# A fused sequence-model layer on eight cores: the down projection gets a PSUM bank of its own, and four instruction orders are replaced

## The edit

`down` accumulates in bank 0, which `build` fills with the pieces of part 1; its first matmul therefore waits for `a_ev` (all six pieces read) and, from chunk 1 on, for the read of the `down` before it. `emptied_6` no longer waits for `f_res`. ScalarE's squares of the result go to `junk`, 512 unused columns of the arena in SBUF, where before they went to bank 0; the wait for `a_ev` moves with the bank from ScalarE to TensorE. All four orders are replaced by new ones. No piece of work is added or left out. The diff, with parts of the four orders left out:

```diff
@@ -154,6 +154,7 @@
         un, state = take(2, P), take(3, P)
         am, tm = take(17 * SUB), take(17 * SUB)
         kg, tri, kd, vt = (take(NBLK, 32) for _ in range(4))
+        junk = take(C)
 
         wdn_flat = wdn[:].rearrange("p k n -> p (k n)")
         late = wdn_flat[:, 0:SPARE].rearrange("p (h t k y) -> p h t k y", h=2, k=3, y=SLOT // 3)
@@ -218,199 +219,199 @@
         def dve_order(begins, steps, phases, radii, fractions, drives, inverse, angles, lead, params, coefs, level, rows_, unpack, scale, normalise, take_, gates, expand, relate, invert, factors, residual, fade, advance, output, attend, hidden, down):
             steps()
             phases()
+            angles(0)
             unpack(0)
-            angles(0)
             radii()
+            scale(0, 0)
+            scale(0, 1)
             fractions()
+            lead(0)
             drives()
             params(0)
-            begins()
-            lead(0)
             coefs(0)
-            scale(0, 0)
+            scale(0, 2)
             level(0, 0)
             level(0, 1)
             level(0, 2)
+            scale(0, 3)
             level(1, 0)
             level(1, 1)
             level(1, 2)
-            scale(0, 1)
-            scale(0, 2)
-            scale(0, 3)
+            unpack(1)
             inverse()
             rows_(0)
...
+            advance(0, 3)
             output(0, 0)
-            advance(0, 3)
+            expand(1, 0)
             level(5, 0)
-            scale(3, 1)
-            expand(1, 0)
             expand(1, 1)
+            level(5, 1)
             output(0, 1)
+            take_(1, 1, 1)
+            expand(1, 2)
             output(0, 2)
-            scale(3, 2)
-            level(5, 1)
+            relate(1, 0)
             level(5, 2)
-            attend(0)
-            expand(1, 2)
-            scale(3, 3)
-            rows_(2)
-            take_(1, 1, 1)
-            relate(1, 0)
-            normalise(2)
             take_(1, 1, 2)
             relate(1, 1)
+            attend(0)
+            scale(3, 3)
             take_(1, 1, 3)
+            rows_(2)
+            relate(1, 2)
             invert(1, 0)
             factors(1, 1)
+            normalise(2)
+            unpack(4)
+            scale(4, 0)
             invert(1, 1)
             hidden(0, 0)
-            relate(1, 2)
             invert(1, 2)
+            residual(1, 0)
+            hidden(0, 1)
             factors(1, 0)
             factors(1, 2)
-            residual(1, 0)
-            hidden(0, 1)
-            unpack(4)
+            hidden(0, 2)
...
             down(0)
+            attend(1)
             expand(2, 0)
             expand(2, 1)
             expand(2, 2)
-            attend(1)
             relate(2, 0)
+            take_(2, 1, 1)
+            take_(2, 1, 2)
+            take_(2, 1, 3)
             relate(2, 1)
-            take_(2, 1, 1)
-            relate(2, 2)
-            take_(2, 1, 2)
             hidden(1, 0)
-            take_(2, 1, 3)
             invert(2, 0)
             invert(2, 1)
             factors(2, 1)
             invert(2, 2)
             factors(2, 0)
+            hidden(1, 1)
+            fade(2, 0)
+            factors(2, 2)
             residual(2, 0)
-            factors(2, 2)
-            fade(2, 0)
-            hidden(1, 1)
             advance(2, 0)
+            relate(2, 2)
+            fade(2, 1)
+            residual(2, 1)
+            advance(2, 1)
+            residual(2, 2)
+            fade(2, 2)
+            advance(2, 2)
+            fade(2, 3)
+            residual(2, 3)
             hidden(1, 2)
-            residual(2, 1)
-            fade(2, 1)
-            advance(2, 1)
-            fade(2, 2)
-            residual(2, 2)
             hidden(1, 3)
-            hidden(1, 4)
-            advance(2, 2)
-            residual(2, 3)
-            fade(2, 3)
-            advance(2, 3)
             output(2, 0)
-            hidden(1, 5)
             output(2, 1)
             output(2, 2)
+            advance(2, 3)
+            attend(2)
+            hidden(1, 4)
+            hidden(1, 5)
             down(1)
-            attend(2)
             hidden(2, 0)
             hidden(2, 1)
             hidden(2, 2)
...
@@ -543,33 +544,33 @@
             down(0)
             keys(2)
             norms(2)
+            attend(1, 0)
+            decays(2, 1)
+            take_(2, 1)
+            attend(1, 1)
+            taken(2, 1)
+            split(2, 0)
             expand(2, 0)
-            attend(1, 0)
-            take_(2, 1)
-            decays(2, 1)
-            attend(1, 1)
-            split(2, 0)
-            taken(2, 1)
-            expand(2, 1)
             hidden(1, 0)
             values(2)
+            hidden(1, 1)
+            expand(2, 1)
+            turned(2)
+            recur(2, 0)
+            split(2, 1)
+            recur(2, 1)
+            hidden(1, 2)
+            recur(2, 2)
             opened(2)
-            hidden(1, 1)
-            turned(2)
-            split(2, 1)
-            hidden(1, 2)
-            recur(2, 0)
             hidden(1, 3)
-            recur(2, 1)
-            hidden(1, 4)
-            recur(2, 2)
             recur(2, 3)
-            hidden(1, 5)
             output(2, 0)
             output(2, 1)
-            down(1)
+            hidden(1, 4)
+            hidden(1, 5)
             attend(2, 0)
             attend(2, 1)
+            down(1)
             hidden(2, 0)
             hidden(2, 1)
             hidden(2, 2)
...
             down(0, 9)
             down(0, 10)
-            values(2, 0)
-            values(2, 1)
-            norms(2)
             attend(1, 0)
             attend(1, 1)
             attend(1, 2)
             attend(1, 3)
+            values(2, 0)
+            norms(2)
+            values(2, 1)
+            values(2, 2)
             spread(2, 1)
-            values(2, 2)
-            products(2)
             values(2, 3)
             second(1)
+            products(2)
             hidden(1, 0, 0)
             hidden(1, 0, 1)
             hidden(1, 0, 2)
             hidden(1, 0, 3)
+            opened(2, 0)
             hidden(1, 1, 0)
-            opened(2, 0)
-            recall(2, 0)
             hidden(1, 1, 1)
             hidden(1, 1, 2)
+            recall(2, 0)
+            opened(2, 1)
             hidden(1, 1, 3)
-            opened(2, 1)
+            down(1, 0)
+            hidden(1, 2, 0)
             opened(2, 2)
             opened(2, 3)
-            hidden(1, 2, 0)
-            down(1, 0)
             hidden(1, 2, 1)
-            down(1, 1)
             hidden(1, 2, 2)
             hidden(1, 2, 3)
             solve(2, 0)
+            gain(2, 0)
             hidden(1, 3, 0)
+            recall(2, 1)
+            down(1, 1)
             down(1, 2)
-            gain(2, 0)
+            hidden(1, 3, 1)
+            solve(2, 1)
             answer(2, 0)
-            recall(2, 1)
-            hidden(1, 3, 1)
+            gain(2, 1)
+            hidden(1, 3, 2)
             down(1, 3)
-            solve(2, 1)
-            hidden(1, 3, 2)
+            recall(2, 2)
+            solve(2, 2)
+            gain(2, 2)
+            answer(2, 1)
+            recall(2, 3)
             hidden(1, 3, 3)
+            solve(2, 3)
             hidden(1, 4, 0)
             hidden(1, 4, 1)
-            gain(2, 1)
+            answer(2, 2)
+            answer(2, 3)
+            down(1, 4)
+            down(1, 5)
+            gain(2, 3)
             hidden(1, 4, 2)
             hidden(1, 4, 3)
-            recall(2, 2)
-            solve(2, 2)
-            answer(2, 1)
-            gain(2, 2)
             hidden(1, 5, 0)
-            down(1, 4)
-            recall(2, 3)
-            hidden(1, 5, 1)
-            down(1, 5)
-            down(1, 6)
-            answer(2, 2)
-            solve(2, 3)
-            down(1, 7)
-            answer(2, 3)
-            gain(2, 3)
-            down(1, 8)
-            down(1, 9)
-            down(1, 10)
             attend(2, 0)
             attend(2, 1)
             attend(2, 2)
             attend(2, 3)
+            down(1, 6)
+            down(1, 7)
+            hidden(1, 5, 1)
+            down(1, 8)
+            down(1, 9)
             second(2)
+            down(1, 10)
             hidden(2, 0, 0)
             hidden(2, 0, 1)
             hidden(2, 0, 2)
@@ -790,19 +791,19 @@
             hidden(2, 2, 3)
             hidden(2, 3, 0)
             hidden(2, 3, 1)
+            down(2, 0)
             hidden(2, 3, 2)
             hidden(2, 3, 3)
             hidden(2, 4, 0)
             hidden(2, 4, 1)
             hidden(2, 4, 2)
+            down(2, 1)
             hidden(2, 4, 3)
-            hidden(2, 5, 0)
-            hidden(2, 5, 1)
-            down(2, 0)
-            down(2, 1)
             down(2, 2)
             down(2, 3)
+            hidden(2, 5, 0)
             down(2, 4)
+            hidden(2, 5, 1)
             down(2, 5)
             down(2, 6)
             down(2, 7)
```

(218 more changed lines are left out.)

68 lines of the change are left out of this document (33 added, 35 removed).

## The computation

```python
# 1. a state-space drive: complex exponentials, summed over 64 modes
h = tok(log_dt, B, inv_A_real, A_imag, x, L=512)
# 2. a gated delta rule, 16 heads, key 16, value 32
n = layernorm(h)
q, k, v, g_out = projections(n)          # 4-tap causal convolution and silu on q, k, v
for t in range(T):
    S = S * exp(g[t]); delta = (v[t] - k[t] @ S) * beta[t]
    S = S + outer(k[t], delta); o[t] = q[t] @ S
o = rmsnorm_per_head(o) * silu(g_out)
h = h + o @ o_w.T
# 3. a feed-forward layer whose weights are unpacked from 4 bits, I = 1408
gate, up = split(layernorm(h) @ w_gu.T)
y = (silu(gate) * up) @ w_down.T
h = h + y / sqrt(mean(y * y) + 1e-6)
```

## The kernel as it stood

| what | value |
|---|---|
| time, median of 2 runs | 332.49 us (330.75 to 334.23) |
| the profiled execution, its own time | 328.88 us |
| its span on the slowest core, core 0 | 327.1 us |
| spans of the eight cores | 321.0 to 327.1 us, granted clock 0.917 to 0.939 |
| busy: PE / DVE / ACT / POOL | 212.2 / 211.5 / 126.8 / 67.2 us |
| 0 to 67 us: DVE busy | 55.36 us |
| 67 to 98 us: DVE busy | 24.16 us |
| 98 to 131 us: PE / DVE busy, clock | 26.78 / 29.70 us, 0.84 |
| 131 to 164 us: PE / DVE busy, clock | 21.09 / 28.49 us, 0.63 |
| 164 to 215 us: PE / DVE busy, clock | 46.43 / 39.04 us, 0.94 |
| 215 to 268 us: PE / DVE busy, clock | 49.52 / 25.76 us, 1.00 |
| 268 to 286 us: PE / DVE busy, clock | 10.62 / 5.79 us, 0.91 |
| 286 to 320 us: PE / DVE busy, clock | 32.67 / 2.39 us, 0.90 |

### Its profile

How to read it: one execution, slowest core, us unless ns; L and a number is a source line. 1 busy time by engine, 2 the same in 40 slices (tenths; PEclk the granted TensorE clock), 3 DMA queues, 4 the chain that set the end, 5 groups by cost and what they waited for, 6 DMA issues and landing times.

```text
span 327.1 us, 9105 instructions; the slowest of 8 cores (321.0 to 327.1 us)
## 1 busy us (share of the span) xinstructions
PE 212.2 (65%) x3760; PEld 173.3 (53%) x3760; DVE 211.5 (65%) x517; ACT 126.8 (39%) x295; POOL 67.2 (21%) x123
## 2 busy tenths in 40 slices
PE   0000011019878598755699998979899996499990
PEld 0000011019867587553388875756887862289940
DVE  5789899856899997899699865654793104201100
ACT  3835211085965548444472141194731103120100
POOL 1888899910000100030110000410000001100000
PEclk9999999999997699655959999999999998959997
DMA  7896001002000000100000052001000000000001
GB/s 135 195 286 159 0 0 45 29 0 49 2 2 2 3 1 4 44 12 2 32 20 2 4 94 58 2 9 27 2 2 2 2 5 13 21 2 0 2 0 32
DMA packets 7401, 10.63 MB, mean 33 GB/s; under 512 B 2240, under 2 KB 4160, under 8 KB 7360
## 3 DMA queue, kind: packets, MB, share of 16 engines
q1 hardware_dynamic: 7360, 10.05, 13.0%
HBM read 9.26 MB, written 0.79 MB: 31 GB/s over the span
## 4 chain that ended last, share of the span: by engine, by line
PE 44%; POOL 18%; issue 17%; DVE 10%; ACT 5%; DMA 2%; SPq 1%; POOLq 0%; DVEq 0%; ACTq 0%
PE ps L1888 25%; PE ps L2073 9%; PE ps L2041 4%; POOL wdn L1421 4%; POOL wdn L1418 2%; DMA drdi<-in_dns 1%; DVE scr L1131 1%; POOL wdn L1441 1%; POOL wdn L1471 1%; DVE tab L1133 1%; DMA wdn<-in_coef 1%; PE ps L1988 1%; POOL wdn L1474 1%; POOL arena L1536 1%; PE ps L2031 1%
## 5 line engine op out<-in xcount | busy, mean ns | idle before, releaser
L1888 PE MATMUL ps<-x2T_sg,wgu 128*128 128x128 f32 x528 | 69.1, 292 | 2.9 <-ACT x2T_sg L1828 2.1
L1888 PEld LDWEIGHTS ps<-x2T_sg,wgu 128*128 128x128 f32 x528 | 66.2, 206 | 6.4 <-ACT x2T_sg L1828 3.0
L1903 PE MATMUL ps<-tab 128*32 128x32 f32 x384 | 5.9, 228 | 49.1 <-DVE tab L1133 49.1
L2073 PE MATMUL ps<-wdn,hid 128*128 128x512 f32 x66 | 32.1, 604 | 0.9 <-issue 0.8
L1903 PEld LDWEIGHTS ps<-tab 128*32 128x32 f32 x384 | 5.1, 140 | 49.9 <-DVE tab L1133 49.2
L1888 PE MATMUL ps<-xT,wqkv 128*128 128x128 f32 x192 | 28.1, 304 | 4.6 <-ACT xT L1669 4.6
L1888 PEld LDWEIGHTS ps<-xT,wqkv 128*128 128x128 f32 x192 | 26.1, 215 | 7.0 <-ACT xT L1669 5.4
L1556 ACT ACT_TABLE_LOAD x22 | 28.2, 1283 | 1.1 <-PEq L2085 0.7
L1391 DVE TENSOR_TENSOR hid<-x2T_sg,ps 128x256 f32<-128x256 f32 (+1 forms) x18 | 7.0, 395 | 26.4 <-ACT x2T_sg L1837 26.4
L1837 ACT ACTIVATE x2T_sg<-ps 128x256 f32<-128x256 f32 (+1 forms) x18 | 6.6, 366 | 38.3 <-PE ps L1888 38.3
L1543 POOL TENSOR_SCALAR stat<-stat 128x1 f32<-128x1 f32 x3 | 0.8, 256 | 88.6 <-ACT ps L1843 88.6
(11 more groups left out here) (269 smaller groups left out, 493.5 us busy)
## 6 DMA issues: line engine op xcount, KB each, us to landing
wqkv<-in_wqkv SPq DMA_DIRECT2D x1, 2048.0 KB, 10.0
code<-in_dnp SPq DMA_DIRECT2D x5, 256.0 KB, 3.5
code<-in_gup SPq DMA_DIRECT2D x6, 192.0 KB, 3.5
wg<-in_wg SPq DMA_DIRECT2D x1, 1024.0 KB, 17.2
wo<-in_wo SPq DMA_DIRECT2D x1, 1024.0 KB, 9.2
out<-htok SPq DMA_DIRECT2D x24, 32.0 KB, 1.7
x2T_sg<-in_gus SPq DMA_DIRECT2D x24, 24.0 KB, 3.0
drdi<-in_dns SPq DMA_DIRECT2D x3, 128.0 KB, 4.9
```

The source lines that it names most:

```text
L1888: i = pe.matmul(dst, left(k), right(k), start=(k == 0), stop=(k == n - 1))
L1903: i = pe.matmul(out_[:, col:col + NB], left, right, start=True, stop=True)
L2073: i = pe.matmul(ps[:, 6, :], hid[:, k, :], wdn[:, k, :], start=(k == 0), stop=(k == KF - 1))
```

## Expected

VectorE was taken to bound the kernel ahead of 164 us, TensorE after. Gains of 1, 2.2, 1.5 and 1.6 us less a 2 us loss made about 4 us, the front cancelling: 328.5 us, range 322.5 to 333.5 us.

## Measured

Faster: a run takes 6.3% less time than it did.

The changed kernel takes 308.3 us in the median of 11 runs (307.66 to 310.25), against 331.91 us for the kernel before in the same session; the ratio is 0.9365, with a 95% interval of 0.933 to 0.940. Every median of measured times here counts all executions, also those in which one die ran at a lower clock than the other, and every ratio only the undisturbed ones, so the ratio stands for 21 us where the two medians differ by 23.6 us. Forecast had been 4 us less (328.5 us, range 322.5 to 333.5 us).

What follows compares the result with a forecast made beforehand.

Steps and rivals of the forecast that it cites:

- Step 1: Whole kernel: VectorE bounds it ahead of 164 us, TensorE from there to the end, busy 32.67 of the last 34 us.
- step 5: Boundary to chunk 1: norms no longer stand ahead of the attention projection, which removes a wait of 1.6 us.
- the sum: Behind 164 us: the predicted gains and the loss together, about 4 us less.
- Step 2: Last chunk's boundary: four down matmuls and a hidden group fill 2.2 us of the 4.3 us second hole; first hole, 1 us.
- Step 3: Last attention projection: it runs at 5.28 us there and at 3.43 us a chunk earlier; 1.5 us counted as gain.
- Step 4: Last chunk's third sub-block: recall, solve and gain stand back to back with nothing between them, a loss of 2 us.
- Step 6: Ahead of 164 us: weight scaling in VectorE's idle time cancels against chunk 1 pieces ahead of VectorE's first sum.
- The strongest way to the other side: Behind the first attention projection: redrawn VectorE order delays the first sum some 5 us, the 4 us are lost: 334 us.

Runs made afterwards that it cites:

- the short fillers: Kernel before plus useless TensorE matmuls in the last chunk boundary's two holes, three and four of them: 326.6 us against 331.32 us, ratio 0.987.

## Afterwards

### Why the prediction was wrong

The change is a new PSUM bank for the down projection and new orders on all engines. The prediction was 328.5 us from 332.49 us; measured were 308.3 us against 331.91 us, ratio 0.9365. It named the right place and direction, but counted 4 us of 21 (the ratio; the two medians differ by 23.6 us).

**Main cause.** TensorE's waits behind the first attention projection are now filled with work that was there anyway: its idle time from there on fell from 15.1 to 2.1 us, and the half-clock stretches behind the holes of the last chunk boundary went with it. Put in one after the other, the parts gave: the bank alone 331.0 to 326.6 us; the new order of the last recurrence and the last boundary 326.6 to 317.4 us; the boundary ahead of chunk 1's feed-forward layer 317.4 to 313.9 us; all in front of it, in another session, a ratio of 0.9365 where these three together have 0.946, so about 3 us more. In the profiled executions the median core ended 19.3 us earlier. Of these, 13.0 us are the idle time, about 2.9 us the clock behind the last transposes (33.6 to 30.7 us for the same work), 0.9 us the clock in the last projection, and 1.5 us the earlier start of the transposes of chunk 0; about 1 us is left over.

**Step 1: TensorE bounds the part behind 164 us, VectorE the part ahead.** Right for the boundaries and the end. But TensorE was idle for 5.2 us from the transposes of chunk 0 to the second projection (162.6 to 219.4 us), and this fell to 0.7 us. Only 1.6 us of it, the wait for the norms in step 5, was in the sum; the other 3.6 us were put at nothing without a reason.

**Step 2: the down pieces and a hidden group put into the second hole of the last boundary take 2.2 us.** This step failed, by a factor of two. They take 4.3 us: in the changed kernel's chain stand 1.72 + 0.89 + 1.72 us between projection and transposes, where the hole was 4.3 us. The page and the chain of the kernel before had it already:

```profile
L2073 PE MATMUL ps<-wdn,hid 128*128 128x512 f32 x66 | 32.1, 604 | 0.9 <-issue 0.8
...
309.92 9.46 PE ps L2073 x22
```

The down projection has 3 x 11 = 33 pieces of one matmul each, and the page shows 66 records: each of these float32 matmuls stands as two. The last 11 pieces take 9.46 us, 0.86 us each. The forecast 2.2 us is what comes out when the time of one record (0.43 us) is taken for that of a piece. For the same reason the pieces put ahead of the projection, two downs, three hidden groups and a gain, are worth about 4.8 us (2 x 0.86 + 3 x 0.89 + 0.4), as much as the latency from the last answer to the attention output in the kernel before (270.1 to 274.9 us). So the first hole went from 3.1 us to nothing, where 1 us was counted.

**Step 3: the clock costs 1.5 us, in the projection alone.** Failed in size and place. In the 7.2 us behind the second hole the granted clock of the slowest core was 0.53 of full speed, so mostly at the lower of the two levels (1.2 GHz), and in the median core the stretch from the last transposes to the last down matmul took 33.6 us where full clock gives 30.7 us. The slow projection itself stood on four of the eight cores only. With seven useless matmuls in the two holes, and nothing else changed, the clock was 1.00 there on all cores and the kernel took 326.6 us against 331.3 us, ratio 0.987 (0.984 to 0.991): the clock alone is worth about 4 us. The Trainium skill, page "TensorE: Matmul & The Clock Gate", section "HAM oscillation — how this bites in real kernels", tells of a loop in which each wait leaves TensorE idle so long that its next burst of matmuls starts at the lower clock. This case agrees: behind the hole of 4.3 us the clock was 0.53, and with the hole filled up to 0.88 us it was 1.00.

**Step 4: recall, solve and gain of the last recurrence back to back cost 2 us.** Failed in size: TensorE's waits in the last recurrence grew from 0.5 to 1.3 us, so this cost 0.8 us. At the same time a wait of 0.7 us for ScalarE's copy behind the transposes of chunk 1 went away, and the idle time from these transposes to the last projection, without the 3.1 us ahead of it, stayed almost as it was, 1.2 us before and 1.3 us after.

**Step 5: the norms no longer hold the second projection up, 1.6 us.** Right in kind, too small: with this boundary added the kernel went from 317.4 to 313.9 us, 3.5 us, since 1.3 us of small waits behind that projection went too.

**Step 6: ahead of 164 us gain and loss cancel.** Right for the first projection itself, which starts at 150.4 us in both; wrong in what follows. The reason given, weight scaling moved into VectorE's idle time there, was also wrong: VectorE's busy time in the first 67 us did not change, 55.36 us on the slowest core in both. It grew later. Kernel before (core 0), then the changed kernel (core 3); the third of the busy times is VectorE's:

```profile
98.00:131.00 33.00, 26.78 (x619) 24.57 (x618) 29.70 (x80) 19.28 (x41) 0.82 (x2) 0.84 0.01 2
131.00:161.00 30.00, 20.21 (x640) 13.92 (x635) 25.52 (x47) 12.26 (x25) 3.97 (x3) 0.60 0.06 16
161.00:210.00 49.00, 42.31 (x862) 36.07 (x863) 39.12 (x101) 17.01 (x34) 4.07 (x6) 0.93 0.17 35
```

```profile
98.00:131.00 33.00, 23.21 (x642) 21.09 (x640) 31.92 (x89) 17.56 (x42) 0.82 (x2) 0.72 0.06 15
131.00:161.00 30.00, 19.91 (x562) 13.86 (x558) 27.60 (x53) 14.53 (x26) 5.13 (x4) 0.78 0.06 14
161.00:210.00 49.00, 46.99 (x861) 39.02 (x860) 34.14 (x89) 14.04 (x32) 5.02 (x4) 0.94 0.16 28
```

From 98 to 161 us VectorE is busy 4.3 us more, and from 161 to 210 us 5.0 us less, while TensorE is busy 4.7 us more there; in the medians of the eight cores it is 3.3 us more, 3.7 us less and 4.6 us more. But this work done early is not the gain by itself. With the new order only up to the transposes behind the first projection, the stretch from there to the second projection took 51.4 us, as with the old order on both sides (51.7 us); with the new order only behind that point, the kernel was slower, 318.5 instead of 313.9 us, because TensorE waited 6.6 us for VectorE. With both, the stretch took 48.2 us. As they were cut here, the order ahead of 161 us and the order behind it only pay together.

**The strongest way to the other side**, a first sum behind the attention projection 5 us late, did not come: the transposes behind it start 1.5 us earlier. The projection itself took 5.8 us where it had taken 7.7 us (medians), at a higher clock (0.78 in place of 0.60 from 131 to 161 us on the slowest cores), and ScalarE's scaling held the transposes up for 4.0 us where it had been 3.1 us.

What stays open: the bank alone took 4.4 us off the measured time. In the median of all executions the slowest core ended 4.4 us earlier (329.2 to 324.8 us) and the median core 3.5 us (325.7 to 322.2 us); the profiled execution of the kernel before, with 324.0 us in its median core, was one of its faster ones. The timelines explain 1.3 us of waiting, 0.8 us of clock behind the last transposes and, on the four cores where the projection had been slow, another 1.6 us; less than 1 us is not accounted for on those four, and over 1 us on the others. And how the last 3 us divide into single moves of pieces was not tried.

### What to carry to other kernels

Size a filler by how often its line appears: divide the records by the number of matmuls in the program before multiplying by a time, or read a run of them in the chain of waits. A hole of TensorE can cost more than its length: look at the granted clock in the stretch behind each hole, and on every core. And where two engines' orders are changed together, price the stretch after the one that seems unchanged: work that an engine does early shows up as a shorter wait tens of microseconds later, and only if the other engine's order can use it.

### What the runs showed of the hardware

Useless work made the kernel faster: seven 128x128 by 128x512 float32 matmuls, 6 us of TensorE's time, in two holes of 3.1 and 4.3 us took over 4 us off 331.3 us (ratio 0.987). The holes left behind, of 0.50 and 0.88 us, did not bring the clock down: it was 1.00 in all five stretches. What a hole costs differs from core to core within one execution of the kernel before: behind the first hole of 3.1 us the projection took 5.3 to 5.4 us on four cores and 3.7 us on the other four, and behind the second hole of 4.3 us the stretch from the transposes to the last down matmul took 33.6 us on five cores and 32.1 to 32.6 us on three, where the same work takes 30.7 us on all eight with the short fillers. With the bank alone the first hole was 1.8 us, and the projection took 3.7 us on every core.
